# Post-norm attention and fp4 feed-forward: a shorter fp4 rounding, GpSimd work moved into the attention, and a new order within a step

### What is the reference?

```python
# x: (4, 2048, 256), 16 heads of width 16, float32 throughout
qkv = (x @ w_qkv + b_qkv).reshape(b, n, 3, H, DH).transpose(2, 0, 3, 1, 4)
# q, k rotated by sin/cos after the first 679 tokens
attn = softmax(einsum('bhqd,bhkd->bhqk', q, k) * scale)
out = einsum('bhqk,bhkd->bhqd', attn, v).transpose(0, 2, 1, 3).reshape(b, n, c)
x = layernorm(x + out @ w_proj + b_proj)

def fp4_quant_dequant(x):            # blocks of 16 along the last dim
    scale = maximum(max(abs(xb)) / 6.0, 1e-12)
    idx = searchsorted([0.25, 0.75, 1.25, 1.75, 2.5, 3.5, 5.0], abs(xb / scale))
    return GRID[idx] * sign(xb) * scale   # GRID 0, .5, 1, 1.5, 2, 3, 4, 6

gate, up = q4(x) @ q4(w_gate).T, q4(x) @ q4(w_up).T      # 256 -> 704
h = silu(gate) * up
return layernorm(x + q4(h) @ q4(w_down).T)               # 704 -> 256
```

### What does the change do?

The power of two that the rounding needs is formed by one operation on the bits (an "and" and a "xor"), and the constant's lower bound is applied inside the addition, in place of an "and", a multiply with maximum, and an addition. GpSimd applies the same bound once more before it subtracts. The block scales of x and h are computed together on adjacent columns. The normalisation of the attention's output and the bias addition are 48 "jobs": 16 of 128x1024 elements and 24 of 128x512 run on GpSimd after head maxima in the attention, with loads and stores through DRAM, and 8 run in the last stage. The projection reads the results directly, with lag 1 in place of 2. Three rings of tiles have five buffers, not four. The loops are gone: all steps are straight code, and the lists have a new order.

```diff
+POWER_BITS, TO_ROUND = 0x40800000, 0x0B400000
...
+X_JOBS = B * N // CHUNK
+JOBS = X_JOBS + B * CT * CHUNKS
+JOB_BUFS = 3
+
+JOB_AT = list(range(X_JOBS)) + [H * (b + 1) + 4 + j for b in range(B - 1) for j in range(CT * CHUNKS)]
+FIRST_LATE = len(JOB_AT)
+
+LATE_FROM = 6
+
+LATE_STORE = 10
+
+
+LONG = 5
...
+            def load_job(j):
+                buf, loaded = jobs[j % JOB_BUFS], job_in[j % JOB_BUFS]
+                if j >= JOB_BUFS:
+                    sp.wait_ge(job_out[j % JOB_BUFS], 16 * (j // JOB_BUFS))
+                if j < X_JOBS:
+                    for s in range(0, 4, 2):
+                        sp.dma_start(buf[:, s * C:(s + 2) * C].rearrange("p (s c) -> p s c", c=C),
+                                     x[j * CHUNK + s * P:j * CHUNK + (s + 2) * P, :].rearrange("(s p) c -> p s c", p=P)
+                                     ).then_inc(loaded, 16)
+                    return
+                b, ct, tokens = job_place(j)
+                if j == X_JOBS + b * CT * CHUNKS:
+                    for p in range(4):
+                        sp.wait_ge(inv_out[p], 16 * (b + 1) * H // 4)
+                heads = slice(ct * 8, ct * 8 + 8)
+                sp.dma_start(buf[:, 0:CHUNK], att_v[b, heads, 0:DH, tokens]).then_inc(loaded, 16)
+                sp.dma_start(buf[:, CHUNK:2 * CHUNK], inv_v[b, heads, tokens].unsqueeze(1).broadcast_to([8, DH, CHUNK])
+                             ).then_inc(loaded, 16)
+
...
+                if g - 2 in JOB_AT:
+                    store_job(JOB_AT.index(g - 2))
+                if g in JOB_AT:
+                    load_job(JOB_AT.index(g))
...
-            def load_tile(b, q, c):
-
-                if not isinstance(q, int):
-                    sp.wait_ge(y_done, b * KT + q * 4 + (c - 3))
-                for ct in range(CT):
-                    heads, tokens = slice(ct * 8, ct * 8 + 8), bass.ds(q * (4 * P) + c * P, P)
-                    sp.dma_start(at_r[c][:, ct], att_v[b, heads, 0:DH, tokens]).then_inc(c_in[c], 16)
-                    sp.dma_start(sm_r[c][:, ct], inv_v[b, heads, tokens].unsqueeze(1).broadcast_to([8, DH, P])
-                                 ).then_inc(c_in[c], 16)
-                sp.dma_start(xr_r[c], x[bass.ds(b * N + q * (4 * P) + c * P, P), :]).then_inc(c_in[c], 16)
-
-
...
+            def load_tile(n):
+
+                b, c = n // KT, n % 4
+                if n >= 4:
+                    sp.wait_ge(y_done, n - 3)
+                tokens = slice(n % KT * P, n % KT * P + P)
+                sp.dma_start(at_r[c], scaled_dram[b].rearrange("c p t -> p c t")[:, :, tokens]).then_inc(c_in[c], 16)
+                sp.dma_start(xr_r[c], xb_dram[n * P:(n + 1) * P, :]).then_inc(c_in[c], 16)
+
...
-                pe.wait_ge(att_n, n.times(1, 1))
+                pe.wait_ge(c_in[n.u], n.quad(32, 32))
...
-            run_steps(pe, TILES, [(7, xT_tile), (2, proj), (7, gate_up), (9, hT_tile), (9, down)])
+            run_straight(TILES, [(7, xT_tile), (1, proj), (7, gate_up), (9, hT_tile), (9, down)])
...
-            run_steps(act, TILES, [
-                (7, xT_out), (14, norm2), (6, norm1), (14, store_out),
-                (2, lambda n: deviation(n, False)), (10, lambda n: deviation(n, True)), (7, silu), (9, hT_out_of_psum)])
+            run_straight(TILES, [
+                (6, norm1), (14, norm2), (7, xT_out), (14, store_out),
+                (7, silu), (2, lambda n: deviation(n, False)), (10, lambda n: deviation(n, True)), (9, hT_out_of_psum)])
...
-                order = [(0, k) for k in range(1, 9)]
-                if len(jobs) > 1:
-                    order = [(int(o[0] == "b"), int(o[1])) for o in "a1 b1 a2 a3 b2 a4 b3 a5 b4 a6 b5 a7 a8 b6 b7 b8".split()]
-                for j, k in order:
-                    for x, xn, m, am, sc, inv, step, at, blocks in jobs[j:j + 1]:
+                for k in range(1, 9):
+                    for x, xn, m, am, sc, inv, step, at, blocks in jobs:
...
+            def scales(p, cols, turn):
+
+                nc.vector.tensor_scalar(q_inv[p][:, cols], q_am[p][:, cols], BELOW / 6.0, 1e-12 * BELOW, ALU.mult, ALU.max
+                                        ).then_inc(q_small, 1)
+                nc.vector.tensor_scalar(q_sc[p][:, cols], q_am[p][:, cols], 1.0 / 6.0, 1e-12, ALU.mult, ALU.max
+                                        ).then_inc(q_small, 1)
+                dve.wait_ge(q_small, turn.times(3, 1))
+                nc.vector.reciprocal(q_inv[p][:, cols], q_inv[p][:, cols]).then_inc(q_small, 1)
+                dve.wait_ge(q_small, turn.times(3, 3))
+
...
+            def powers_h(n):
+                dve.wait_ge(h_scaled, n.times(1, 1))
+                nc.vector.tensor_scalar(hm_r[n.u % 2].bitcast(I32), hh_r[n.u].bitcast(I32), POWER_BITS, TO_ROUND,
+                                        ALU.bitwise_and, ALU.bitwise_xor).then_inc(h_power, 1)
+
...
+            def round_h(n):
+                dve.wait_ge(h_power, n.times(1, 1))
+                nc.vector.scalar_tensor_tensor(out=hh_r[n.u], in0=hm_r[n.u % 2], scalar=ROUND, in1=hh_r[n.u],
+                                               op0=ALU.max, op1=ALU.add).then_inc(hq_step, 1)
 
...
+                largest_h(h)
+                dve.wait_ge(q_max, n.times(2, 0))
+                scales(p, slice(0, HB.stop), n)
+                scale_x(n)
+                scale_h(h)
+                powers_x(n)
+                round_x(n)
+                powers_h(h)
+                round_h(h)
 
...
-            run_steps(dve, TILES, [
-                (3, lambda n: inverse_std(n, False)), (11, lambda n: inverse_std(n, True)),
-                (10, residual2), (2, residual1), (2, lambda n: variance(n, False)), (10, lambda n: variance(n, True)),
-                (6, quantise_xh), (8, quantise_last_h), (7, silu_up)])
+            run_straight(TILES, [
+                (2, residual1), (3, lambda n: inverse_std(n, False)), (11, lambda n: inverse_std(n, True)), (6, quantise_xh), (8, quantise_last_h), (10, residual2),
+                (2, lambda n: variance(n, False)), (10, lambda n: variance(n, True)), (7, silu_up)])
...
+            def job(j):
+
+                buf = jobs[j % JOB_BUFS]
+                pool.wait_ge(job_in[j % JOB_BUFS], 32 * (j // JOB_BUFS + 1))
+                if j < X_JOBS:
+                    v = buf.rearrange("p (s c) -> p s c", c=C)
+                    nc.gpsimd.tensor_tensor(v, v, bp_bc[:, :].unsqueeze(1).broadcast_to([P, 4, C]), ALU.add
+                                            ).then_inc(job_done, 1)
+                else:
+                    nc.gpsimd.tensor_tensor(buf[:, 0:CHUNK], buf[:, 0:CHUNK], buf[:, CHUNK:2 * CHUNK], ALU.mult
+                                            ).then_inc(job_done, 1)
+
...
-            def normalise(n):
-                pool.wait_ge(c_in[n.u], n.quad(80, 80))
-                nc.gpsimd.tensor_tensor(at_r[n.u], at_r[n.u], sm_r[n.u], ALU.mult).then_inc(att_n, 1)
-                nc.gpsimd.tensor_tensor(xr_r[n.u], xr_r[n.u], bp_bc[:, :], ALU.add).then_inc(xb_done, 1)
+            def late_job(n):
+                j = (n.c - LATE_FROM) // 2 + FIRST_LATE
+                if n.c % 2 == 0 and FIRST_LATE <= j < JOBS:
+                    job(j)
 
             def rounded(t, m, sc, step, at, done, blocks):
 
                 v = t.rearrange("p (b e) -> p b e", e=BLK)
+                nc.gpsimd.tensor_scalar(m, m, ROUND, None, ALU.max).then_inc(step, 1)
+                pool.wait_ge(step, at[0])
                 nc.gpsimd.tensor_tensor(t, t, m, ALU.subtract).then_inc(step, 1)
-                pool.wait_ge(step, at)
+                pool.wait_ge(step, at[1])
                 nc.gpsimd.tensor_tensor(v, v, sc.unsqueeze(2).broadcast_to([P, blocks, BLK]), ALU.mult).then_inc(done, 1)
 
             def round_x(n):
-                pool.wait_ge(xq_step, n.times(8, 8))
-                rounded(xh_r[n.u], xm_r[n.u % 2], x_sc[n.u % 2], xr_step, n.times(1, 1), xh_done, C // BLK)
+                pool.wait_ge(xq_step, n.times(1, 1))
+                rounded(xh_r[n.u], xm_r[n.u % 2], q_sc[n.u % 2][:, XB], xr_step, [n.times(2, k) for k in (1, 2)], xh_done, C // BLK)
 
             def round_h(n):
                 p, nb = n.u % 2, FH // BLK
                 for hf in range(2):
                     cols = slice(hf * FH, (hf + 1) * FH)
-                    pool.wait_ge(hq_step, n.times(8, 8))
-                    rounded(hh_r[n.u][:, cols], hm_r[p][:, cols], h_sc[p][:, hf * nb:(hf + 1) * nb], hr_step,
-                            n.times(2, hf + 1), hq_done, nb)
-
-            run_steps(pool, TILES, [(1, normalise), (6, round_x), (8, round_h)])
+                    pool.wait_ge(hq_step, n.times(1, 1))
+                    rounded(hh_r[n.u][:, cols], hm_r[p][:, cols], q_sc[p][:, HB.start + hf * nb:HB.start + (hf + 1) * nb], hr_step,
+                            [n.times(4, 2 * hf + k) for k in (1, 2)], hq_done, nb)
+
+            run_straight(TILES, [(6, round_x), (8, round_h), (8, late_job)])
 
```

(146 more changed lines are left out.)

6 lines of the change are left out of this document (5 added, 1 removed).

### What did one profiled run look like?

The page is one execution under the profiler, slowest core; times in us unless marked ns, Lnnn a source line. Parts: engine busy times, 40 slices in busy tenths (PEclk is TensorE's granted clock), DMA queues, the critical chain, the costliest instruction groups (busy, mean ns, idle before and its releaser), DMA issues.

```text
span 3719.1 us, 72610 instructions
## 1 busy us (share of the span) xinstructions
PE 3441.3 (93%) x27752; PEld 1547.0 (42%) x27752; DVE 3425.8 (92%) x3879; ACT 2633.9 (71%) x4870; POOL 713.3 (19%) x883
## 2 busy tenths in 40 slices
PE   7769999999999999999999999999999788888887
PEld 4433333333333333333333333333333366666665
DVE  8898999999999999999999999999999298989997
ACT  4442888888888888888888888888888633333333
POOL 6880000000000000000000000000000155555554
PEclk9885999999999999999999999999999899999999
DMA  5451111111111111111111111111111111111110
GB/s 159 141 180 67 40 51 45 40 44 49 43 39 49 46 41 43 50 44 39 47 48 41 41 50 45 40 45 48 43 40 48 43 44 46 45 45 45 45 38 19
DMA packets 121421, 196.69 MB, mean 53 GB/s; under 512 B 28742, under 2 KB 83238, under 8 KB 108838
## 3 DMA queue, kind: packets, MB, share of 16 engines
q1 hardware_dynamic: 111916, 184.26, 14.9%
q10 hardware_dynamic: 9216, 8.39, 0.7%
HBM read 139.55 MB, written 51.38 MB: 51 GB/s over the span
## 4 chain that ended last, share of the span: by engine, by line
PE 69%; issue 10%; POOL 8%; DVE 8%; ACT 2%; DMA 1%; SPq 1%; POOLq 0%; ACTq 0%; DVEq 0%
PE ps L584 35%; PE ps L637 31%; POOL v_all L1168 3%; DVE arena L942 2%; DVE arena L947 1%; POOL arena L1168 1%; POOL arena L1170 1%; ACT arena L801 1%; POOL arena L1162 1%; PE ps L624 1%; POOL arena L1163 1%; ACT arena L810 1%; DVE arena L935 1%; DVE arena L965 1%; PE ps L717 1%
## 5 line engine op out<-in xcount | busy, mean ns | idle before, releaser
L965 DVE TENSOR_REDUCE arena<-ps 128x1 f32<-128x1024 f32 x2048 | 2495.2, 1222 | 114.5 <-PE ps L584 98.3
L810 ACT ACTIVATE arena<-ps 128x512 f32<-128x512 f32 x4096 | 2226.0, 598 | 358.5 <-PE ps L624 273.7
L584 PE MATMUL ps<-kst,qst 48*128 48x512 f32 x4096 | 1519.6, 452 | 27.9 <-DMA qst<-qk_parts 23.6
L624 PE MATMUL ps<-qst,kst 51*128 51x512 f32 x4096 | 1491.1, 447 | 0.0
L637 PE MATMUL ps<-arena 128*32 128x256 f32 x16384 | 1309.5, 392 | 70.5 <-ACT arena L801 66.6
L584 PEld LDWEIGHTS ps<-kst,qst 48*128 48x128 f32 x4096 | 613.9, 188 | 885.4 <-DVE arena L965 718.1
L637 PEld LDWEIGHTS ps<-arena 128*32 128x32 f32 x16384 | 326.3, 108 | 795.4 <-issue 457.0
L624 PEld LDWEIGHTS ps<-qst,kst 51*128 51x128 f32 x4096 | 605.4, 185 | 10.9 <-ACT arena L810 7.4
L1145 POOL TENSOR_TENSOR arena<-arena,ones 128x16 bf16<-128x16 f32 x64 | 14.3, 224 | 2493.6 <-DVE arena L970 2493.6
L727 PE MATMUL ps<-wdT,arena 128*128 128x256 f32 (+1 forms) x768 | 194.3, 405 | 35.3 <-ACT arena L848 35.3
L717 PE MATMUL ps<-wgT,arena 128*128 128x352 f32 x512 | 207.7, 489 | 3.5 <-DVE v_all L1075 2.5
(11 more groups left out here) (101 smaller groups left out, 2295.2 us busy)
## 6 DMA issues: line engine op xcount, KB each, us to landing
qk_parts<-arena SPq DMA_DIRECT2D x32, 1024.0 KB, 7.4
kst<-qk_parts SPq DMA_DIRECT2D x128, 256.0 KB
qst<-qk_parts SPq DMA_DIRECT2D x128, 256.0 KB
kst<-qk_parts SPq DMA_DIRECT2D x128, 128.0 KB
qst<-qk_parts SPq DMA_DIRECT2D x128, 128.0 KB
att<-arena SPq DMA_DIRECT2D x256, 34.0 KB
arena<-in_xT SPq DMA_DIRECT2D x16, 512.0 KB, 8.2
arena<-att SPq DMA_DIRECT2D x128, 64.0 KB
```

Of the source, the lines that this page charges most:

```text
L584: mm = nc.tensor.matmul(ps[:, i % S_BANKS, :], q[SROW:SROW + STACK, qt * P:(qt + 1) * P], k[SROW:SROW + STACK, kc * CHUNK:(kc + 1) * CHUNK ...
L624: nc.tensor.matmul(ps[:, bank_of_t(g.c, i), :], kst[g.u % 2][first:first + ROWS, kb * P:(kb + 1) * P], qst[g.u % 2][first:first + ROWS, qb ...
L810: nc.scalar.activation(pt[kb % 2][:, qb * CHUNK:(qb + 1) * CHUNK], ps[:, bank_of_t(g.c, i), :], ACT.Exp).then_inc(p_ready, 1)
L965: nc.vector.tensor_reduce(mx[g.u % 2][:, i // 2, i % 2:i % 2 + 1], ps[:, bank:bank + 2, :].rearrange("p b t -> p (b t)"), AX.X, ALU.max).t ...
```

### How long did it take before?

| | |
|---|---|
| median of 3 runs | 3718.93 us (3711.93 to 3724.78) |
| profiled execution | 3720.92 us, span 3719.1 us |
| PE busy over the span | 3441.3 us (93%) |
| DVE busy | 3425.8 us (92%) |
| ACT busy | 2633.9 us (71%) |
| POOL busy | 713.3 us (19%) |

### What was expected?

The prediction took VectorE to bound the last stage before the change and TensorE after it. 68 steps saving 0.9 us each gave 60 us, with nothing to 5 us for the jobs: 3661 us, 8 times in 10 between 3630 and 3693.

### Faster or slower?

The edit saved 1.6% of the run time.

The changed kernel takes 3659.26 us (3655.65 to 3666.63, 4 runs), the kernel before 3717.77 us beside it. The ratio is 0.9844, 95% interval 0.9821 to 0.9868. The profiled execution's span fell from 3719.1 to 3659.7 us, by 59.4 us.

A forecast was written before the change was run, and what follows sets the result against it.

The forecast's parts named there:

- VectorE's 10.3 us a step fall by 1.6 to 8.7 us: Last stage: VectorE loses the multiply with maximum, one reciprocal (0.24 us) and two small scalings (0.15 us together).
- The removed operation: VectorE's multiply with maximum in the last stage, put at 0.93 us for h and 0.285 us for x.
- VectorE bounds the stage: Last stage before the change: VectorE, busy 10.3 us a step, is the bound, with TensorE close behind at 10.0 us.
- The step can't go below about 10.0 us, TensorE's busy time: Last stage after the change: TensorE's 10.0 us a step are unchanged, so TensorE becomes the bound.
- Its wait for GpSimd goes, its wait for the copy of h stays at 0.6 us a step: TensorE, last stage: wait for GpSimd, 41.0 us over 48 tiles, mostly goes; wait for ScalarE's copy, 29.6 us, stays.
- GpSimd stays below the step: Last stage: GpSimd loses two operations of 0.73 us a step, gains three bounds, and stays below the step.
- A step of 10.6 us, 60 us saved, and 0 to 5 us for the jobs in the attention: Last stage: 68 steps save 0.9 us each; attention: about 80 us of GpSimd jobs beside the heads cost 0 to 5.
- The rival: Attention: jobs' queue traffic holds TensorE up 2.5 us in 40 heads, 100 us, about 3760 us; chance of slower 0.06.

### Why was the prediction right in sum and wrong in its reason?

**The main cause.** The shorter time comes from the new schedule (a projection a step ahead and a new order, with straight code) and from GpSimd's work moved into the attention. With both, and the old rounding put back, the kernel took 3671.2 us against 3719.5 us before: 48 of some 60 us. The new rounding is the last 12 us, and it has them only because GpSimd's work was moved: with GpSimd's two operations per tile in the last stage it changed nothing (3700.5 us with it, 3698.1 without), and in the old schedule it made the kernel slower, 3733.2 against 3712.1 us. Built up one by one: straight code -5 (3712.1), the schedule with five buffers and combined scales -14 (3698.1), GpSimd's work moved -27 (3671.2), the rounding -12 (3659.3). The -5 and the -12 are hardly clear of the scatter of 10 us and more between runs of one kernel. The terms depend on each other. Taken away from the full change, the order was worth 37 us, GpSimd's relief 41 us, and lag 1 187 us, since the new order without it stalls.

**"VectorE's 10.3 us a step fall by 1.6 to 8.7 us."** This step failed. They fell to 9.5 us. The removed operation was sized right: 0.93 and 0.29 us. What was missed is what GpSimd does to the operations beside it. Its new maximum costs 1.06 + 2 x 1.10 us a step, and next to it VectorE's bit operation on x went from 0.29 to 0.73 us, its rounding of x from 0.43 to 0.69, its scaling of h from 0.88 to 1.05 and its bit operation on h from 0.52 to 0.63: 0.98 us given back, and the small scalings 0.13 more; only the rounding of h became 0.23 us shorter. The forms are not to blame: with GpSimd idle the new bit operation and rounding of x take 0.29 and 0.43 us. 1.22 + 0.23 - 0.98 - 0.13 is 0.34 us, and against the kernel with the old rounding and the same schedule VectorE's step is indeed 9.9 - 9.5 = 0.4 us shorter.

**"VectorE bounds the stage."** In three steps of four this was the wrong reading of a busy engine. With the old VectorE work, of 9.9 us a step, they already ran at 9.56 us, TensorE's own pace. It holds for the fourth step, which has the layernorm's arithmetic. There VectorE is busy 14.0 us of 15.3 with the new schedule alone, 12.1 of 13.4 with GpSimd's work moved too, and 11.2 of 12.4 in the changed kernel, and nearly all that GpSimd's relief and the rounding gained is there. What held the kernel before was that the engines waited for each other in turns: its steps took 13.3, 10.6, 9.8 and 12.5 us. In the new schedule VectorE begins with a residual whose projection is a step old. With the lists back in the old order the projection waits 1.3 us a step for that residual; with the projection back at lag 2 VectorE waits up to 6.9 us for the projection.

**"The step can't go below about 10.0 us, TensorE's busy time."** The floor was 9.56 us. In one of the three other steps, at a granted clock of 1.00, TensorE is busy 9.30 us and waits 0.26 us for the copy of the transposed h. TensorE does the same products as before, but its granted clock rose from 0.94 to 0.975 in the steady part, so its busy time, slow stretches included, fell from 10.0 to 9.56 us a step. The total of its idle time is not what lowers the clock: with the lists in the old order it was busy only 86% of the time, in waits of at most 1.53 us, and the clock stayed at 1.00. In the changed kernel every fall from 3050 to 3550 us came with a wait of 1.78 us or more in a fourth step. Busy time of TensorE at a clock under 1.0 is not a floor.

**"Its wait for GpSimd goes, its wait for the copy of h stays at 0.6 us a step."** Both held: the first is no longer among the waits, the second is 36.9 us for 49 tiles, 0.75 us a step. About three quarters of it are in every fourth step, with the square root and its table load ahead of the copy.

**"GpSimd stays below the step."** It did, at 84% busy, but that was no proof that it costs nothing. It shares something with VectorE. Moving two of its operations per tile away, with the old rounding in place, took VectorE from 10.3 to 9.9 us a step. With its two operations per tile back, and lag 1 kept, VectorE needed 10.7 us a step for the same operations that take 9.5 us, and the kernel 3700.5 us. By the Trainium skill, "SBUF — State Buffer", section "Who interferes with whom", a VectorE instruction with two inputs in SBUF contends with a GpSimd instruction that reads SBUF, and so does one of its two-port modes; the second to start waits for the whole of the first. The traces agree: an 8-element operation takes 0.16 us alone and 0.76 us beside GpSimd, and the residuals, with one input in PSUM, take 0.41 to 0.42 us in every kernel.

**"A step of 10.6 us, 60 us saved, and 0 to 5 us for the jobs in the attention."** The total was right by luck, by errors that cancel. The 63 steps from the first tile's gate product to the last one's save 70.4 us, 1.1 us each, where 68 steps of 0.9 us had been counted. But 13 us go elsewhere. The wait between attention and first gate product grew by 6.3 us. It is 35.1 to 36.6 us in the kernels with jobs and 30.4 to 31.7 us in those without, in either order, so it belongs to the jobs: the first two late jobs' loads stand in the queue ahead of the tiles', and the fifth projection waited 6.5 us for its own. And the attention ended 6.9 us later in the profiled run; 6.2 us of that is one head at half the granted clock, which is not the jobs' doing. Such a fall came after a wait of 1.33 us in four of the ten kernels, two with jobs and two without. The forty jobs themselves cost the heads nothing that shows, 40.79 us per head with one or without.

**The rival, jobs whose loads and stores hold up each head's maxima by 2.5 us,** did not happen: the heads with a job took 40.79 us like the others.

**What stays open.** The jobs with the old order and lag 2 were not run, and five buffers were not taken apart from the order: with four, the first residual would wait for a layernorm that stands behind it in VectorE's list. They may be a part of the schedule's gain. In 550 us of the kernel before, with four buffers, VectorE's residuals waited 33.2 us for ScalarE to free one. With the new rounding and straight code, still with four, they waited 68.8 us in 400 us. With the full change in the old order, so with five, they had no such wait. How much of the schedule's gain is VectorE's order and how much ScalarE's was not tried either. Why the clock fell in that one head is not settled: before it TensorE had stood idle for 1.33 us, where the 62 such waits of the attention have a mean of 65.8 / 62 = 1.06 us. But a wait of 1.33 us stands before that head in nine of the ten kernels, and the clock fell there in three of them.

### What carries over to other kernels?

When two engines are both busy for most of a stage, as here 88% and 90%, look at the lengths of single steps before taking the busier one for the bound: steps of 9.8 to 13.3 us over a floor of 9.56 us are waits in turns, and the lag and the place in the list decide them. Count an operation moved to GpSimd, or added there, twice: once on GpSimd and once as the longer VectorE operations beside it. A lag and an order belong together: the order that is worth 37 us with lag 1 makes the kernel 187 us slower with lag 2.

### What did the runs show of the hardware that was not expected?

- GpSimd's maximum of one tile with a constant takes 1.10 us for 128x352 and 1.06 us for 128x256 elements, more than its subtraction of two tiles of those sizes in the same kernel, 1.07 and 0.80 us.
- VectorE's layernorm operations on 8 elements took 0.16 us beside an idle GpSimd and, with the new schedule alone, 0.76 and 0.78 us beside a busy one. The length of a chain of tiny operations thus depends on where GpSimd's operations fall.
- After TensorE had stood idle for 2.94 us, its granted clock fell, to 0.63 over the next 4.5 us; after 3.48 us, in a fourth step of the changed kernel where a late job of 1.45 us had stretched VectorE's 0.52 us operation to 1.58 us, that step took 15.53 us. Eight later fourth steps of that kernel all had a wait of 1.78 us: in four of them the clock fell and the step took 12.8 us, in the other four it did not and the step took 11.08 us. By the Trainium skill, "TensorE: Matmul & The Clock Gate", section "HAM oscillation — how this bites in real kernels", gaps in a loop can leave each next burst on the cold clock. The fourth steps agree in part: where the clock fell they paid for the wait and again for the clock after it, but the same wait did not always bring the fall.
